# A cross-attention and expert kernel: warm-up transposes, an early gelu table, and new orders on four engines

## The chip, the cores and the metric

The kernel runs on one core of a Trainium2 chip. The metric is the device time of one execution in microseconds (us). The core has TensorE (PE, with its weight loads as PEld), VectorE (DVE), ScalarE (ACT), GpSimd (POOL) and SyncE (SP, which here only starts transfers). Each works through a list of instructions of its own, in order, and stops at a semaphore until another engine or a transfer has raised it.

## The reference

Four sequences of 256 tokens of width 128 go through two layers; each is a gated cross-attention and a gated mixture of experts, both after a layer norm.

```python
# x, ctx: (4, 256, 128)
x = x + tanh(g_xattn[0]) * slots(layernorm(x), ctx)     # 3 iterations; softmax over the slots, then a GRU cell
x = x + tanh(g_ffn[0])   * experts0(layernorm(x))       # 8 experts 128->128, top 2, softmax of the two logits
x = x + tanh(g_xattn[1]) * attention(layernorm(x), ctx) # one head of 64, repeated 16 times before Wo
x = x + tanh(g_ffn[1])   * experts1(layernorm(x))       # 8 experts 128->512->128 with gelu, top 2

def slots(h, ctx):                       # what one iteration does
    q = rmsnorm(h) @ Wq.T
    attn = softmax(q @ k.T * SCALE, axis=-2)
    attn = attn / (attn.sum(-1, keepdims=True) + EPS)
    return gru_cell(attn @ v, h)
```

## The kernel before

The four sequences are numbered s = 0 to 3 and run through the first layer and the attention of the second as four streams, interleaved; sequences 0 and 1 (the first half) are ahead, 2 and 3 (the second half) follow. Everything is kept on the core: weights are loaded once, and the loads are issued by SP in a fixed order, in two halves for x and ctx.

For the last block the two halves are the unit. Half h has 32 units n (8 experts by 4 pieces of the hidden width), numbered 0 to 63 over both halves. A unit is `up(n)` on TensorE (three matmuls of 512 columns, since the product is split in a high and a low part), `gelu(n)` on ScalarE (two activations: `hh`, and the full one into `hx`, which the trace names c_tok), `gelu_low(n)` on VectorE (`hl`, the difference), and `down(n)` on TensorE (three matmuls of 512 columns, two units behind `up`). After four units `gate_output(k)` on VectorE multiplies the expert's output with its gate row `wbc`, and `add_output(k)` on GpSimd adds it to the half's sum `acc`. The gate rows are written to memory and read back by SP in the order `store_gates(0)`, 8 rows, `store_gates(1)`, 4 rows, `store_half(0)`, 4 rows; a row's buffer is one of four. At a half's end `sum_tokens(h)` transposes `acc`, `add_sum(h)` adds it to x, `last_tokens` and `store_sum` do the same with the last expert and write the output tile. In the second half the last expert is done in two pieces, `last_output(0)` and `last_output(1)`.

The order on each engine is written out by hand, as a list of calls at the end of the engine's block; nothing reorders it afterwards. Steps of a stream have names with (s, i), sequence and iteration, or (s, k), sequence and layer norm. GpSimd has, besides small steps such as `slot_rstd(s, i)` (the rsqrt of the slots' mean squares, `rst`) and `norm_rstd(s, k)`, the splitting of the last block's weights in high and low parts (`split_up(e)`, `split_down(e)`), the folding of Wo (`fold_wo`), the high part of the first experts' weights (`we0_high`), and the routing of the first experts (`route_masks`, `route_gates`, `sum_experts`).

TensorE begins with a wait for the identity and goes straight to the first context tile, which it transposes as soon as it has landed:

```python
            pe.wait_ge(id_ready, 1)
            context_columns(0); vec_a_(); slot_query_keys(); slot_keys(0); input_transposes(); state_transposes()
            first_columns(0); first_columns(1); value_gates(); hidden(0, 1); hidden(1, 1); rstd_rows(0, 1)
```

The load of ScalarE's activation table isn't in the source. It stands before the first activation whose function the loaded table doesn't have: at the start, before the first `gelu(0)`, before `attn_exps(2)` and again before the gelu behind it.

Of the kernel before, what the change touches and what calls it, by code (L numbers as in the profile page):

```python
# [5 lines left out]
def flamingo_gated_two_layer_kernel(  # L6
# [56 lines left out]
    with ctx:  # L63
# [9 lines left out]
        inv_d = sb("inv_d", [P, 1])  # L73
        iota8 = sb("iota8", [P, NE])
# [205 lines left out]
        LAG = 2  # L280

# [107 lines left out]
        def _(pool):  # L389
# [126 lines left out]
            split_down(5); norm_rstd(0, 1); norm_rstd(1, 1); route_masks(0); route_gates(0); route_masks(1)  # L516
            route_gates(1); sum_experts(0, 0); sum_experts(1, 0); sum_experts(0, 1); slot_rstd(2, 3)
            sum_experts(1, 1); norm_rstd(0, 2); norm_rstd(1, 2); slot_rstd(3, 3); split_up(6); split_down(6)
            split_up(7); norm_rstd(0, 3); norm_rstd(1, 3); norm_rstd(2, 1); norm_rstd(3, 1); route_masks(2)
            route_gates(2); add_output(1); sum_experts(2, 0); route_masks(3); route_gates(3); sum_experts(2, 1)  # L520
            sum_experts(3, 0); norm_rstd(2, 2); sum_experts(3, 1); norm_rstd(3, 2); add_output(2); add_output(3)
            split_down(7); add_output(4); norm_rstd(2, 3); norm_rstd(3, 3); add_output(5); add_output(6)
            add_output(9); add_output(10); add_output(11); add_output(12); add_output(13); add_output(14)

        @block.scalar
        def _(act):
# [158 lines left out]

            def gelu(n):
# [10 lines left out]
            context_columns(0); context_squares(0); slot_keys(0); input_weights(); state_weights(); first_slots(0)  # L697
            first_slots(1); value_gates(); hidden(0, 1); hidden(1, 1); rstd_rows(0, 1); rstd_rows(1, 1)
            context_squares(1); context_columns(1); exps(0, 1); vectors(); slot_values(0, 1); attn_weights()
# [23 lines left out]
            for n in range(3, 6):  # L723
                gelu(n)
# [3 lines left out]
            for n in range(14, 17):  # L728
                gelu(n)
            normalise(2, 2); gelu(17); query_columns(2); gelu(18); normalise(3, 2); gelu(19); query_columns(3)  # L730
            gelu(20); attn_exps(2); attn_exps(3); gelu(21); weight_columns(2); weight_columns(3)
            for n in range(22, 26):
                gelu(n)
            normalise(2, 3); gelu(26); normalise(3, 3); norm_high(2, 3); norm_high(3, 3)
            for n in range(27, 31):
                gelu(n)
# [778 lines left out]
```

## Time and profile before

| | |
|---|---|
| time, median of 3 runs | 221.6 us (221.39 to 222.69) |
| the profiled execution's own time | 221.58 us |
| its span, first to last instruction | 219.6 us |
| TensorE busy | 202.1 us, 92% of the span |
| ScalarE busy | 169.3 us, 77% |
| VectorE busy | 167.0 us, 76% |
| GpSimd busy | 102.5 us, 47% |
| granted TensorE clock, mean | 0.992 |

The time of an execution is the span and some 2 us around it. Matmuls overlap, and the end of each is modelled, so a busy TensorE is not one at its peak; what counts are the starts of its rows. Rows say when an instruction began, how long it took, and in brackets how long its engine had stood idle before it and what ended that.

### The profile page before, as it was taken

The numbers are of one execution on the slowest core, as the hardware profiler recorded it, in microseconds if no ns is written. First come the engines' busy times: TensorE is split into PE (matmuls) and PEld (weight loads), VectorE is DVE, ScalarE is ACT, GpSimd is POOL, SyncE is SP. The second block draws the span as 40 slices with busy tenths as digits, with TensorE's granted clock in tenths as the row PEclk, the third lists the DMA queues.
The fourth block names the chain that finished last, engine by engine and source line by source line (L and its number), as shares of the span: only waits on it lengthen the run. The fifth ranks groups of instructions, "written<-read, shape, count | busy, mean of one in ns | idle before, by whom it ended". The sixth has DMA issues, their size and how long they took to land.

```text
span 219.6 us, 3600 instructions
## 1 busy us (share of the span) xinstructions
PE 202.1 (92%) x1061; PEld 163.0 (74%) x1061; DVE 167.0 (76%) x537; ACT 169.3 (77%) x403; POOL 102.5 (47%) x148
## 2 busy tenths in 40 slices
PE   1999999999988969988999999987999999999993
PEld 1588889998868848875888777766875878888871
DVE  2656776996899797788998779845979647866664
ACT  2597789798656585969788688898887897999980
POOL 3642969869952996720044974352412003333330
PEclk9999999999999996999999999999999999999999
DMA  4795314211210000000024201010000410270001
GB/s 124 198 190 188 116 50 138 56 49 48 97 51 0 1 0 0 4 0 0 3 72 154 65 1 51 0 48 0 0 3 0 140 54 1 66 177 0 0 0 48
DMA packets 15352, 12.05 MB, mean 55 GB/s; under 512 B 1694, under 2 KB 12246, under 8 KB 15334
## 3 DMA queue, kind: packets, MB, share of 16 engines
q1 hardware_dynamic: 15334, 11.84, 19.0%
q8 instruction: 8, 0.13, 0.3%
q14 instruction: 10, 0.08, 0.1%
HBM read 11.28 MB, written 0.56 MB: 54 GB/s over the span
## 4 chain that ended last, share of the span: by engine, by line
PE 67%; DVE 16%; POOL 6%; ACT 4%; issue 3%; DMA 2%; ACTq 0%; SPq 0%; DVEq 0%; POOLq 0%
PE PS L1411 16%; PE PS L1137 6%; PE PS L1138 6%; PE PS L1139 6%; PE PS L1132 5%; PE PS L1233 5%; PE PS L1258 4%; POOL q L491 3%; DVE hl L1011 2%; PE PS L1250 2%; PE PS L1218 2%; PE PS L1251 2%; PE PS L1268 2%; DMA c_tok<-in_ctx 2%; PE PS L1270 1%
## 5 line engine op out<-in xcount | busy, mean ns | idle before, releaser
L1011 DVE TENSOR_TENSOR hl<-c_tok,hh 128x512 fp32r<-128x512 f32 x64 | 47.6, 745 | 19.1 <-ACT c_tok L695 18.6
L692 ACT ACTIVATE hh<-PS,vec 128x512 fp32r<-128x512 f32 x64 | 44.2, 690 | 10.8 <-PE PS L1139 6.7
L695 ACT ACTIVATE c_tok<-PS,vec 128x512 f32<-128x512 f32 x64 | 43.9, 685 | 0.0
L510 POOL TENSOR_TENSOR late<-late 128x512 f32<-128x512 f32 x12 | 18.1, 1512 | 48.4 <-DVE late L1024 48.4
L1137 PE MATMUL PS<-xh,w1h 128*128 128x512 f32 x64 | 26.5, 414 | 2.5 <-ACT c_tok L695 1.9
L1411 PE MATMUL PS<-hh,w2h 128*128 128x512 f32 x64 | 26.8, 419 | 0.7 <-DVE hl L1011 0.6
L471 POOL TENSOR_TENSOR rs<-ve,neg_half 128x2 f32<-128x2 f32 x12 | 10.2, 846 | 35.5 <-DVE ve L895 35.4
L1138 PE MATMUL PS<-xl,w1h 128*128 128x512 f32 x64 | 25.3, 395 | 0.0
L1139 PE MATMUL PS<-xh,w1l 128*128 128x512 f32 x64 | 25.3, 395 | 0.0
L1411 PE MATMUL PS<-hh,w2l 128*128 128x512 f32 x64 | 25.3, 395 | 0.0
L1411 PE MATMUL PS<-hl,w2h 128*128 128x512 f32 x64 | 25.1, 392 | 0.0
L1137 PEld LDWEIGHTS PS<-xh,w1h 128*128 128x128 f32 x64 | 12.0, 188 | 5.6 <-ACT c_tok L695 2.3
L1411 PEld LDWEIGHTS PS<-hh,w2h 128*128 128x128 f32 x64 | 12.0, 188 | 5.2 <-DVE hl L1011 2.5
L1411 PEld LDWEIGHTS PS<-hh,w2l 128*128 128x128 f32 x64 | 12.0, 188 | 2.9
L1139 PEld LDWEIGHTS PS<-xh,w1l 128*128 128x128 f32 x64 | 12.0, 188 | 2.9
L1138 PEld LDWEIGHTS PS<-xl,w1h 128*128 128x128 f32 x64 | 12.1, 188 | 2.4
L1411 PEld LDWEIGHTS PS<-hl,w2h 128*128 128x128 f32 x64 | 12.1, 189 | 2.1
L1233 PE MATMUL PS<-slots,kqT 128*128 128x256 f32 x48 | 13.1, 401 | 0.0
L1258 PE MATMUL PS<-pv,E 128*128 128x129 f32 x96 | 12.7, 277 | 0.0
L1268 PE MATMUL PS<-xh,gxwh 128*128 128x256 f32 x36 | 11.7, 325 | 1.1 <-DVE xl L850 1.0
L828 DVE CUSTOM_DVE_ANT_0 E<-PS,zz,crs 128x256 f32<-128x256 f32 x24 | 10.7, 481 | 2.3 <-PE PS L1233 2.2
L599 ACT ACTIVATE E<-E,neg_max 128x256 f32<-128x256 f32 x24 | 11.9, 501 | 0.5 <-DVE neg_max L832 0.4
(232 smaller groups left out, 527.6 us busy)
## 6 DMA issues: line engine op xcount, KB each, us to landing
wbc<-gates_dram SPq DMA_DIRECT2D x16, 256.0 KB, 3.5
w1r<-in_L_ffn_W SPq DMA_DIRECT2D x8, 256.0 KB, 2.6
w2r<-in_L_ffn_W SPq DMA_DIRECT2D x8, 256.0 KB, 3.0
x_tok<-in_x SPq DMA_DIRECT2D x2, 256.0 KB, 3.4
c_tok<-in_ctx SPq DMA_DIRECT2D x2, 256.0 KB, 3.7
late<-in_L_xattn_Wo SPq DMA_DIRECT2D x1, 512.0 KB, 5.9
wbc<-in_L_ffn_We SPq DMA_DIRECT2D x1, 512.0 KB, 6.1
out_x<-pn_tok SPq DMA_DIRECT2D x1, 256.0 KB, 2.5
```

Of the source, the lines that this page charges most:

```text
L510: pool.tensor_tensor(acc[:, half_cols(h)], acc[:, half_cols(h)], yg[k % 2], ALU.add).then_inc(y1_added, 1)
L599: last = act.activation(E[:, t, :], E[:, t, :], ACT.Exp, bias=neg_max[:, t:t + 1], accum_out=row_sum[:, t:t + 1])
L692: act.activation(hh[n % NH][:, :], up_bank(n), ACT.Gelu, bias=b)
L695: act.activation(hx[n % 2], up_bank(n), ACT.Gelu, bias=b).then_inc(gelu_ready, 1)
L1011: dve.tensor_tensor(hl[n % NH][:, :], hx[n % 2], hh[n % NH][:, :].bitcast(f32), ALU.subtract).then_inc(hl_ready, 1)
L1137: pe.matmul(bank, xhi, whi, start=True, stop=False)
L1138: pe.matmul(bank, xhi, wlo, start=False, stop=False)
L1139: return pe.matmul(bank, xlo, whi, start=False, stop=True)
L1233: last = pe.matmul(SC(s)[:, m * S:(m + 1) * S], kqT[:, t * P:(t + 1) * P], slots[:, cols(s)], start=True, stop=True)
L1258: last = pe.matmul(SC(s)[:, kt * (D + 1):(kt + 1) * (D + 1)], E[:, t, kt * P:(kt + 1) * P], pv[:, t, :], start=(m == 0), stop=(m == MT - 1))
L1268: pe.matmul(bank, gxwh[:, w], xh[:, cols(s)], start=start, stop=False)
L1411: last = pe.matmul(down_bank(k), w[:, e, c, :], x[n % NH][:, :], start=start, stop=stop)
```

## The change

Four things change. TensorE does 14 transposes of the identity into a PSUM bank that nothing reads, before its first real work. ScalarE gets one activation of a single column with the gelu function, ahead of the last GRU steps of sequences 2 and 3. In the output sums of the second half nothing moves to another engine: they remain on GpSimd. And the call lists of GpSimd, ScalarE, VectorE and TensorE are written in another order. SP's list is as it was.

```diff
+        gelu_col = sb("gelu_col", [P, 1])
...
+        WARM = 14
...
             first_rstd(0); first_slot_rstd(0); context_rstd(0); first_rstd(1); context_rstd(1); first_slot_rstd(1)
-            split_up(0); split_down(0); split_up(1); slot_rstd(0, 2); slot_rstd(1, 2); split_down(1); split_up(2)
-            split_down(2); split_up(3); fold_wo(); slot_rstd(0, 3); split_down(3); slot_rstd(1, 3); slot_rstd(2, 2)
-            split_up(4); split_down(4); gate_low(); half_gate(); slot_rstd(3, 2); we0_high(); split_up(5); we0_low()
...
-            route_gates(2); add_output(1); sum_experts(2, 0); route_masks(3); route_gates(3); sum_experts(2, 1)
-            sum_experts(3, 0); norm_rstd(2, 2); sum_experts(3, 1); norm_rstd(3, 2); add_output(2); add_output(3)
...
+            we0_high(); split_up(0); split_down(0); split_up(1); slot_rstd(0, 2); slot_rstd(1, 2); fold_wo()
+            split_down(1); split_up(2); split_down(2); split_up(3); slot_rstd(2, 2); slot_rstd(0, 3); half_gate()
+            slot_rstd(1, 3); split_down(3); split_up(4); slot_rstd(3, 2); we0_low(); split_down(4); split_up(5)
...
+            route_masks(2); route_gates(2); sum_experts(2, 0); route_masks(3); route_gates(3); sum_experts(2, 1)
+            sum_experts(3, 0); norm_rstd(2, 2); sum_experts(3, 1); norm_rstd(3, 2); add_output(1); add_output(2)
...
+            def load_gelu():
+
+                act.wait_ge(consts, 4)
+                act.activation(gelu_col[:, :], inv_d[:, :], ACT.Gelu)
...
-            weight_columns(0); attn_exps(1); exps(3, 3); slot_values(3, 3); update_columns(2, 3); weight_columns(1)
-            normalise(0, 3); reset_gate(2, 3); update_columns(3, 3); norm_high(0, 3); update_gate(2, 3)
-            normalise(1, 3); reset_gate(3, 3); norm_high(1, 3); candidate(2, 3); update_gate(3, 3); gelu(0)
...
+            weight_columns(0); attn_exps(1); exps(3, 3); weight_columns(1); update_columns(2, 3); slot_values(3, 3)
+            load_gelu(); reset_gate(2, 3); normalise(0, 3); update_gate(2, 3); normalise(1, 3); update_columns(3, 3)
+            candidate(2, 3); norm_high(0, 3); norm_high(1, 3); reset_gate(3, 3); attn_keys(2); gelu(0)
...
-            route_top(1); candidate(2, 2); route_index(1); keep_slots(2, 2); reset_state(3, 2); add_experts(0, 0)
-            new_part(2, 2); candidate(3, 2); new_slots(2, 2); add_experts(1, 0); add_experts(0, 1); keep_slots(3, 2)
...
+            route_top(1); route_index(1); add_experts(0, 0); reset_state(3, 2); new_slots(2, 2); candidate(3, 2)
+            keep_slots(3, 2); add_experts(1, 0); add_experts(0, 1); add_experts(1, 1); mean_squares(2, 3)
...
-            router_top(1); gelu_low(29); gate_output(6); gelu_low(30); router_gates(1); gelu_low(31); gelu_low(32)
-            gate_columns(1)
...
+            router_gates(1); gelu_low(32); gelu_low(33); gate_columns(1); gate_output(6)
...
-            add_sum(0); gelu_low(44); gate_output(10); gelu_low(45); store_sum(0)
...
+            gate_output(11); gelu_low(49); store_sum(0)
...
-            add_sum(1); last_output(0); last_output(1); store_sum(0, 1); store_sum(1, 1)
+            last_output(0); add_sum(1); last_output(1); store_sum(0, 1); store_sum(1, 1)
...
+            def warm_up():
+
+                for _ in range(WARM // MT):
+                    transposes(PS[:, 3, :], lambda j: ident[:, :], MT)
...
             pe.wait_ge(id_ready, 1)
-            context_columns(0); vec_a_(); slot_query_keys(); slot_keys(0); input_transposes(); state_transposes()
-            first_columns(0); first_columns(1); value_gates(); hidden(0, 1); hidden(1, 1); rstd_rows(0, 1)
...
+            warm_up()
+            context_columns(0); vec_a_(); slot_query_keys(); state_transposes(); input_transposes(); slot_keys(0)
+            first_columns(0); value_gates(); first_columns(1); hidden(0, 1); rstd_rows(0, 1); hidden(1, 1)
...
-            sum_tokens(1); down(62); down(63); last_tokens(0, 1); last_tokens(1, 1)
+            down(62); down(63); sum_tokens(1); last_tokens(0, 1); last_tokens(1, 1)
```

On TensorE, at the start of the program, these instructions stood in a row before (PS is PSUM, ident the identity, c_tok the context, mq the projection of the keys, wih and whh the GRU's weights, tok the normalised x):

```order
L1132 MATMUL PS<-ident,c_tok 128x128 x4
L1143 MATMUL PS<-ident,rows_a 128x8
L1147 MATMUL PS<-wq,wk 128x128
L1176 MATMUL PS<-ctxT,mq 128x512
L1132 MATMUL PS<-ident,wih 128x128 x3
L1132 MATMUL PS<-ident,whh 128x128 x3
L1132 MATMUL PS<-ident,tok 128x128 x4
L1163 MATMUL PS<-wihT,wv 128x384
```

and now these:

```order
L1141 MATMUL PS<-ident 128x128 x14
L1141 MATMUL PS<-ident,c_tok 128x128 x4
L1157 MATMUL PS<-ident,rows_a 128x8
L1161 MATMUL PS<-wq,wk 128x128
L1141 MATMUL PS<-ident,whh 128x128 x3
L1141 MATMUL PS<-ident,wih 128x128 x3
L1190 MATMUL PS<-ctxT,mq 128x512
L1141 MATMUL PS<-ident,tok 128x128 x2
L1177 MATMUL PS<-wihT,wv 128x384
```

The 14 transposes are new, and the 512-column product moves behind the transposes of whh and wih.

On ScalarE, before the first gelu (hh), these stood in a row before (L617 is reset_gate, L622 update_gate, L627 the candidate, L644 normalise, L649 norm_high):

```order
L644 ACTIVATE tok<-x_tok,nmr,rs 128x128
L617 ACTIVATE PS<-PS,b_gate 128x256
L649 ACTIVATE xh<-PS 128x256
L627 ACTIVATE cand<-cand,vec_a 128x256
L622 ACTIVATE PS<-PS,b_gate 128x256
L692 ACT_TABLE_LOAD
L692 ACTIVATE hh<-PS,vec 128x512
```

and now these, some places earlier (the same steps are L620, L625, L630, L647 and L652 there):

```order
L611 ACTIVATE pv<-pn_tok,pv 128x128 x2
L692 ACT_TABLE_LOAD
L692 ACTIVATE gelu_col<-inv_d 128x1
L620 ACTIVATE PS<-PS,b_gate 128x256
L647 ACTIVATE tok<-x_tok,nmr,rs 128x128
```

The table load goes ahead of reset_gate(2, 3) and of both normalise steps.

On VectorE, in the second half, these stood in a row before (x_tok is add_sum(0), pn_tok store_sum(0), late a gate_output, the last one here gate_output(12)):

```order
L1040 TENSOR_TENSOR x_tok<-PS,x_tok 128x512
L1011 TENSOR_TENSOR hl<-c_tok,hh 128x512
L1024 SCALAR_TENSOR_TENSOR late<-PS,vec,wbc 128x512
L1011 TENSOR_TENSOR hl<-c_tok,hh 128x512
L1048 TENSOR_TENSOR pn_tok<-PS,x_tok 128x512
L1011 TENSOR_TENSOR hl<-c_tok,hh 128x512 x3
L1024 SCALAR_TENSOR_TENSOR late<-PS,vec,wbc 128x512
L1011 TENSOR_TENSOR hl<-c_tok,hh 128x512 x4
L1024 SCALAR_TENSOR_TENSOR late<-PS,vec,wbc 128x512
```

and now these, up to the same gate_output(12):

```order
L1018 TENSOR_TENSOR hl<-c_tok,hh 128x512 x4
L1031 SCALAR_TENSOR_TENSOR late<-PS,vec,wbc 128x512
L1018 TENSOR_TENSOR hl<-c_tok,hh 128x512
L1055 TENSOR_TENSOR pn_tok<-PS,x_tok 128x512
L1018 TENSOR_TENSOR hl<-c_tok,hh 128x512 x3
L1031 SCALAR_TENSOR_TENSOR late<-PS,vec,wbc 128x512
```

store_sum(0) stands one gate_output closer to gate_output(12): three units ahead of it, where there were seven and another gate_output.

## Rows read from the trace of the kernel before

**Rows 1.** Busy time by stretch: us, then PE, PEld, DVE, ACT, POOL, clock.

```profile
14.50:60.00 45.50, 45.28 (x298) 39.76 (x298) 35.50 (x141) 36.81 (x119) 34.20 (x41) 1.00 0.34 99
60.00:100.50 40.50, 35.29 (x215) 29.34 (x213) 34.84 (x148) 27.78 (x87) 23.60 (x44) 0.96 0.03 8
100.50:135.00 34.50, 33.66 (x161) 26.12 (x161) 30.25 (x101) 28.70 (x61) 16.05 (x30) 1.00 0.16 48
135.00:169.10 34.10, 31.74 (x153) 24.49 (x153) 26.63 (x71) 29.69 (x56) 11.12 (x10) 1.00 0.05 16
169.10:215.30 46.20, 46.10 (x202) 36.47 (x201) 31.84 (x45) 38.78 (x62) 10.04 (x6) 1.00 0.18 52
```

**Rows 2.** Timeline of TensorE, first 18 us: start, duration, engine, line, out<-in [idle before].

```profile
4.79 1.08 PE L1132 MATMUL PS<-ident,c_tok 128*128 128x128 f32 x4 [4.79 <-DMA c_tok<-in_ctx]
...
7.32 2.08 PE L1176 MATMUL PS<-ctxT,mq 128*128 128x512 f32 x2 [0.52 <-DVE mq L757]
...
14.46 0.66 PE L1132 MATMUL PS<-ident,c_tok 128*128 128x128 f32 x4
...
17.01 1.02 PE L1176 MATMUL PS<-ctxT,mq 128*128 128x512 f32 x2
```

**Rows 3.** Timeline of GpSimd: the identity.

```profile
1.17 0.29 POOL L393 TENSOR_SCALAR_AFFINE_SELECT ident<-ident 128x128 f32<-128x128 f32 x1 [0.20 <-POOL ident L390]
```

**Rows 4.** Chain of waits that ended last: ten transposes of TensorE.

```profile
9.40 1.99 PE PS L1132 x10
```

**Rows 5.** Timeline of VectorE: the first score reduction.

```profile
14.47 0.48 DVE L828 CUSTOM_DVE_ANT_0 E<-PS,zz,crs 128x256 f32<-128x256 f32 x1 [1.04 <-PE PS L1233]
```

**Rows 6.** Timeline of ScalarE: reset_gate(2, 3), the table load, the first gelu.

```profile
96.37 0.45 ACT L617 ACTIVATE PS<-PS,b_gate 128x256 f32<-128x256 f32 x1 [1.16 <-PE PS L1270]
...
100.64 1.28 ACT L692 ACT_TABLE_LOAD   x1
101.94 0.69 ACT L692 ACTIVATE hh<-PS,vec 128x512 fp32r<-128x512 f32 x1
```

**Rows 7.** Timeline of GpSimd: add_output(1).

```profile
121.39 1.29 POOL L510 TENSOR_TENSOR late<-late 128x512 f32<-128x512 f32 x1
```

**Rows 8.** Timeline of VectorE: the first of add_experts(1, 0).

```profile
76.57 0.35 DVE L948 SCALAR_TENSOR_TENSOR x_tok<-PS,gw,x_tok 128x128 f32<-128x128 f32 x1 [0.64 <-POOL gw L503]
```

**Rows 9.** Timeline of VectorE: gelu_low(30).

```profile
164.96 1.83 DVE L1011 TENSOR_TENSOR hl<-c_tok,hh 128x512 fp32r<-128x512 f32 x1
```

**Rows 10.** Timeline of VectorE: store_sum(0), gelu_low(49), gate_output(12).

```profile
189.09 0.68 DVE L1048 TENSOR_TENSOR pn_tok<-PS,x_tok 128x512 f32<-128x512 f32 x1
...
194.07 0.68 DVE L1011 TENSOR_TENSOR hl<-c_tok,hh 128x512 fp32r<-128x512 f32 x1
...
198.97 0.75 DVE L1024 SCALAR_TENSOR_TENSOR late<-PS,vec,wbc 128x512 f32<-128x512 f32 x1
```

**Rows 11.** SP's timeline: the gate rows behind the first half's output.

```profile
190.23 1.49 SPq L366 DMA_DIRECT2D wbc<-gates_dram  x3
```

**Rows 12.** Landings of gate rows: the one issued at 190.23, then all 16.

```profile
DMA to landing us min/median/max: 4.9/4.9/4.9
...
DMA to landing us min/median/max: 3.0/3.5/5.2
```

**Rows 13.** Timeline of TensorE: down(53).

```profile
200.87 0.40 PE L1411 MATMUL PS<-hh,w2h 128*128 128x512 f32 x1
```

**Rows 14.** Timeline from 212.5: sum_tokens(1), add_sum(1), the two last_output.

```profile
212.81 0.63 PE L1132 MATMUL PS<-ident,late 128*128 128x128 f32 x4
...
214.16 0.68 DVE L1040 TENSOR_TENSOR x_tok<-PS,x_tok 128x512 f32<-128x512 f32 x1
...
215.30 0.88 DVE L1035 SCALAR_TENSOR_TENSOR late<-PS,vec,wbc 128x256 f32<-128x256 f32 x2 [0.46 <-PE PS L1411]
```

**Rows 15.** Timeline of GpSimd: slot_rstd(0, 3) and slot_rstd(2, 2).

```profile
44.47 0.70 POOL L467 TENSOR_TENSOR rst<-mse,neg_half 128x2 f32<-128x2 f32 x1 [1.15 <-DVE mse L818]
...
49.30 0.70 POOL L467 TENSOR_TENSOR rst<-mse,neg_half 128x2 f32<-128x2 f32 x1 [1.00 <-DVE mse L818]
```

More of the change, by code:

```diff
@@ L519, in _ @@
[L519 to L523 removed]
+            sum_experts(1, 1); norm_rstd(0, 2); norm_rstd(1, 2); slot_rstd(3, 3); split_down(5); split_up(6)
@@ L525, in _ @@
+            add_output(14)
         @block.scalar
@@ L729, in _ @@
+            for n in range(15, 20):
                 gelu(n)
[L730 to L735, printed above, removed]
+            query_columns(2); gelu(20); normalise(3, 2); gelu(21); query_columns(3); gelu(22); attn_exps(2)
@@ L736, in _ @@
+            attn_exps(3); gelu(23); weight_columns(3); gelu(24); weight_columns(2); gelu(25); gelu(26)
+            normalise(3, 3); gelu(27); normalise(2, 3); norm_high(3, 3); gelu(28); norm_high(2, 3)
+            for n in range(29, 32):
                 gelu(n)
             router_tanh(1)
-            for n in range(31, 64):
+            for n in range(32, 64):
                 gelu(n)
@@ L1109, in _ @@
-            for n in range(41, 44):
+            add_sum(0); gelu_low(37); gate_output(7)
+            for n in range(38, 41):
                 gelu_low(n)
-            add_sum(0); gelu_low(44); gate_output(10); gelu_low(45); store_sum(0)
-            for n in range(46, 49):
+            gate_output(8); gelu_low(41); gate_output(9)
+            for n in range(42, 45):
                 gelu_low(n)
-            gate_output(11)
-            for n in range(49, 53):
+            gate_output(10)
+            for n in range(45, 49):
+                gelu_low(n)
@@ L1116, in _ @@
+            gate_output(11); gelu_low(49); store_sum(0)
+            for n in range(50, 53):
                 gelu_low(n)
@@ L1471, in _ @@
+            up(28); norm_columns(3, 3); down(26); up(29); norm_columns(2, 3); down(27); up(30); router(1); down(28)
+            up(31); router_tokens(1); down(29); up(32); down(30); up(33); down(31); up(34); gate_columns(1); down(32)
+            up(35); down(33); up(36); down(34); up(37); sum_tokens(0); down(35)
+            for n in range(38, 42):
                 up(n)
                 down(n - LAG)
-            up(27); norm_columns(2, 3); down(25); norm_columns(3, 3); up(28); down(26); router(1); up(29); down(27)
@@ L1474, in _ @@
-            router_tokens(1)
-            for n in range(30, 33):
-                up(n)
-                down(n - LAG)
-            up(33); gate_columns(1); down(31)
-            for n in range(34, 42):
-                up(n)
-                down(n - LAG)
-            last_tokens(0); up(42); sum_tokens(0); down(40)
+            up(42); last_tokens(0); down(40)
             for n in range(43, 64):
```

220 lines of the change are left out of this document (110 added, 110 removed).

## The prediction

> **What bounds the kernel now.** I read the stages first, then each stage's waits. In the busy time by stretch [rows 1] TensorE is the engine to follow. From 14.5 to 60 it is busy 45.28 of 45.5 us and from 169.1 to 215.3 it is busy 46.10 of 46.2, so in these two stretches only fewer or shorter matmuls help, or an earlier start. From 60 to 100.5 it stands 40.5 - 35.29 = 5.2 us, and from 100.5 to 135 another 0.8. VectorE is busy 34.84 of the 40.5 us from 60 to 100.5, so what TensorE waits for there comes out of VectorE's and GpSimd's queues. Before 14.5 the time goes into the first load and into matmuls that run slowly: the same four transposes of c_tok take 1.08 us at 4.79 and 0.66 at 14.46, the same 512-column product 2.08 us at 7.32 and 1.02 at 17.01 [rows 2]. That is a factor of two, 1.2 against 2.4 GHz. The column of the granted clock reads 1.00 throughout there, so at the start it is the durations that tell. Ahead of the slow rows TensorE had done nothing.
>
> **The sum** is made against the profiled execution's own 221.58 us (span 219.6), which is the median of the three runs within 0.02.
>
> **Warm-up transposes.** They add 14 transposes that wait for nothing but ident, ready at 1.17 + 0.29 = 1.46 us [rows 3]. At the slow rate ten transposes take 1.99 us in the chain of waits [rows 4], so 14 take 2.8 and are over at 4.3, ahead of the load that TensorE waits for until 4.79 [rows 2]. That load covers them; without the cover they would cost 2.8. At the 0.27 us apiece of the first four rows (1.08 / 4) they would end at 5.2 and push everything by 0.45. If the clock is up by the time that the load lands, the four transposes give back 0.42, the 512-column product 1.06, and ten transposes at 0.11 instead of 0.20 another 0.9: 2.4 together. The new order also puts the 512-column product behind the transposes of whh and wih, which fills TensorE's wait for the projection of the keys, some 0.3. The two together end at the row that opens the first iteration, the score reduction that waits for TensorE until 14.47 [rows 5]. From there TensorE is full up to 60, so nearly all of it is kept. Ends: +0.45 and -2.7. I take -2.3, since nothing else in the first 60 us stands long enough to eat it.
>
> **The one-column gelu.** The table load of 1.28 us stands between up(0) and the first gelu, at 100.64; the gelu follows at 101.94 [rows 6]. TensorE was not stopped by it, having up(1) and the router to do, so at most the 0.5 us by which ScalarE was behind up(0) comes back, and perhaps nothing. The load goes in front of reset_gate(2, 3), where ScalarE waited 1.16 us for TensorE until 96.37 [rows 6]. That hole covers all but 0.12 of it. Queued behind it are reset_gate, normalise(0, 3) and normalise(1, 3), for which norm_columns waits. Ends: -0.5 and +0.12; I take -0.2.
>
> The Trainium skill, ScalarE: Activation LUTs, section What ACT_TABLE_LOAD costs, gives a switch 1.38 us of drain besides 1.28 of loading. The trace does not agree: the gelu starts 0.02 us after the load's end. By the page the hole would be overrun by 1.5 us instead of 0.12, and the sum would be 1.4 us higher.
>
> **GpSimd in the middle.** add_output(1) took 1.29 us at 121.39 between the gates of sequence 2 and its expert sums [rows 7], and the whole run of GpSimd there lies on the chain that ended last. Now it comes after norm_rstd(3, 2). Stream 2 also begins its second layer earlier than stream 3, so that their two routings meet less on GpSimd. Nothing needs add_output(1) soon: sum_tokens(0) now comes after up(37). TensorE had only some such waits to lose here (0.8 us up to 135, then 34.1 - 31.74 = 2.4 up to 169.1 [rows 1]), so the ends are 0 and -1.3. I take -1.0, near the row.
>
> **Orders from 60 to 100.5.** VectorE stood 0.64 us until 76.57 for the gates of sequence 1 [rows 8]; its list now has reset_state(3, 2) and keep_slots(3, 2) in that place (one stood ahead of the gates of sequence 0, the other behind add_experts(0, 1)). Ends: 0, and the 5.2 us that TensorE stands in the whole stretch. I take -0.6, the row's own hole. we0_high moves from between two splits into the time when GpSimd waits for the first weights and is hidden there; I give it nothing.
>
> **Router of the second half.** The subtraction for down(30) took 1.83 us at 164.96 [rows 9] and not 0.69, right behind gate_output(6), whose add_output(6) had begun on GpSimd. Now gate_output(6) stands behind gate_columns(1), and the router's steps don't queue behind the slow row. Ends 0 and -1.1, the excess; I take -0.4, since add_output(6) meets another subtraction instead.
>
> **store_sum(0), a cost.** It moves from behind gelu_low(45) to behind gelu_low(49). It ended at 189.77 before [rows 10], and SP, in order, then sent the output and three gate rows, the first at 190.23 [rows 11]; that one landed 4.9 us after its issue [rows 12], at 195.1, and gate_output(12) wanted it at 198.97 [rows 10]. Behind gelu_low(49), which starts at 194.07, store_sum(0) ends near 195.35, the whole queue shifts by 5.6 us, and the gates land at 200.7. gate_output(12) then waits 1.7 us, and behind it on VectorE stands gelu_low(53). down(53) needs that at 200.87 [rows 13] and had about 0.5 us in hand (198.97 + 0.75 + 0.68 = 200.4). So TensorE stands 1.2 us in a stretch in which it makes up nothing. A landing in 3.0 us instead (the fastest gates in the trace; these were four that shared the queues with the output) would make it 0, one in 5.2 makes it 1.5. I take +1.2, the landing of the very row.
>
> **The last sums.** sum_tokens(1) ran at 212.81 and add_sum(1) at 214.16, in the shadow of down(62) and down(63) [rows 14]. Now sum_tokens(1) follows down(63), and add_sum(1), 0.68 us, stands between the two last_output instructions, whose first began at 215.30. The second one starts later by most of that, and with it the last transposes and the last store. Ends 0 and +0.7; I take +0.6.
>
> Sum: -2.3 - 0.2 - 1.0 - 0.6 - 0.4 + 1.2 + 0.6 = -2.7, which gives 221.58 - 2.7 = **218.9 us**. With each term's spread around it, 216.9 to 220.7.
>
> **Rivals.** *The transposes do not raise the clock.* Then the first term is nothing, the early rows stay at 1.2 GHz, and the time is 218.9 + 2.3 = 221.2. For it: in the trace the rows were still slow at 9.4 though TensorE had been at work since 4.79, part of that time on transposes, with gaps. Against it: the change to short rows came right after the ten transposes at 9.40 [rows 4], so work of that kind does not prevent it. Chance 0.25. The Trainium skill, TensorE: Matmul & The Clock Gate, section Part 4: PE-mode transpose, says that transposes do not count as work for the clock as other matmuls do, and so speaks for this rival; no run here settles it yet.
>
> *The orders fill more of the holes.* TensorE stands 5.2 + 0.8 + 2.4 = 8.4 us between 60 and 169.1 [rows 1]. My terms take 2.0 of these. If half go, 4.2, the time is 218.9 - 2.2 = 216.7. For it: every engine's list is new in this stretch. Against it: VectorE is near full there, and its work does not shrink. Chance 0.20.
>
> *Slower: one stream's rsqrt behind another's.* GpSimd now has slot_rstd(2, 2) ahead of slot_rstd(0, 3). Before, the first ran at 49.30 and the second at 44.47 [rows 15], 4.83 us apart. If stream 2 doesn't come forward, stream 0's third iteration waits for it, and with it rstd_rows, scores and all that follows: 218.9 + 4.8 = 223.7, slower than before. It decides from the point at which mse(2, 2) is written later than mse(0, 3). Against it: TensorE's and VectorE's lists bring stream 2 forward too. Chance 0.08.
>
> **How the numbers follow.** Forecast 0.42, the rivals 0.25, 0.20 and 0.08, and 0.05 for what I don't see. A measurement of this kernel can tell about 1% (2.2 us) from no change, so faster means under 219.4. Two thirds of the forecast's share (0.28), the second rival (0.20) and 0.04 of the rest make 0.52 faster; the other third, the first rival and a little make 0.41 the same; 0.07 slower. The range reaches from the second rival, with its own spread, to just short of the third: 214.8 to 223.0.
>
> **What would show it.** The 512-column product in the first 10 us near 1.0 us, and the first score reduction near 12 instead of 14.5: the warm-up works. A table load ahead of reset_gate(2, 3) and none before the first gelu. GpSimd's sums of sequence 2 right after its gates. A gap of about 1.2 us on TensorE before down(53), with VectorE waiting for wbc. The last add_sum between the last outputs, and last_output(1) about 0.6 us after its old distance from down(63). It is wrong if the first stretch doesn't shorten, or if a wait on rst, absent before, opens between 38 and 50 us.

## The result, and the profile after

The changed kernel takes 221.37 us in the median of 20 executions (219.34 to 223.32), the kernel before 221.77 in 20 (221.35 to 222.82). The ratio is 0.9948 with an interval of 0.9928 to 0.9968, so the change saves 1.1 us (0.7 to 1.6). Predicted were 2.7. Executions of the changed kernel lie 4.0 us apart, those of the kernel before 1.5. The ratio leaves out the four longest executions of the changed kernel (222.83 to 223.32 us) as slow ones, so it shows more than the two medians, which lie 0.4 us apart. The profiled execution is one of the long ones, 222.83 us with a span of 221.0, so it is read for its waits and not for its length.

Busy time by stretch, with the cuts of [rows 1] moved along with the first reduction, up(0) and the last outputs (us, then PE, PEld, DVE, ACT, POOL, clock):

```profile
14.09:60.00 45.91, 45.40 (x302) 40.52 (x302) 35.91 (x139) 37.84 (x122) 31.01 (x36) 1.00 0.31 88
60.00:100.09 40.09, 35.39 (x211) 29.16 (x210) 35.01 (x151) 28.29 (x86) 27.00 (x49) 0.96 0.07 20
...
168.70:214.98 46.28, 44.95 (x197) 35.19 (x195) 31.69 (x44) 38.07 (x60) 11.81 (x7) 1.00 0.20 52
```

From 60 to up(0) TensorE still stands 4.7 us, and the last stretch, which was full, now has 1.3 us of idle TensorE in it.

The start, on TensorE:

```profile
1.51 3.25 PE L1141 MATMUL PS<-ident 128*128 128x128 f32 x14 [1.51 <-POOL ident L395]
4.59 1.11 PE L1141 MATMUL PS<-ident,c_tok 128*128 128x128 f32 x4
...
7.25 0.87 PE L1141 MATMUL PS<-ident,whh 128*128 128x128 f32 x3 [0.62 <-DVE mq L764]
...
8.55 1.91 PE L1190 MATMUL PS<-ctxT,mq 128*128 128x512 f32 x2
```

and the first score reduction, on VectorE:

```profile
14.09 0.48 DVE L835 CUSTOM_DVE_ANT_0 E<-PS,zz,crs 128x256 f32<-128x256 f32 x1 [0.27 <-PE PS L1247]
```

The 14 transposes are hidden by the load (the context's follow at 4.59, and at 4.79 before), but the rows behind them run at 1.2 GHz as before: four transposes take 1.11 us and the 512-column product 1.91 [rows 2]. The first reduction comes 0.38 us earlier than in [rows 5], not 2.3.

The table load, on ScalarE:

```profile
93.63 1.28 ACT L692 ACT_TABLE_LOAD   x1
94.93 0.20 ACT L692 ACTIVATE gelu_col<-inv_d 128x1 f32<-128x1 f32 x1
95.04 0.43 ACT L620 ACTIVATE PS<-PS,b_gate 128x256 f32<-128x256 f32 x1
...
101.07 0.69 ACT L700 ACTIVATE hh<-PS,vec 128x512 fp32r<-128x512 f32 x1 [0.29 <-PE PS L1148]
```

It is where it was forecast, and the first gelu no longer has it in front [rows 6]: it starts 0.98 us behind up(0), and 1.44 before.

GpSimd: the rsqrt for the last iteration of sequence 2, and the sums of sequence 2, where add_output(1) stood [rows 7]:

```profile
79.97 0.73 POOL L469 TENSOR_TENSOR rst<-mse,neg_half 128x2 f32<-128x2 f32 x1
...
119.83 0.73 POOL L482 TENSOR_TENSOR cand<-E 128x256 f32<-128x256 f32 x1 [1.86 <-ACT E L664]
```

In the place of add_output(1) there is now a wait of 1.86 us for ScalarE.

The second half: store_sum(0) and gate_output(12) on VectorE, down(53) on TensorE:

```profile
192.92 0.68 DVE L1055 TENSOR_TENSOR pn_tok<-PS,x_tok 128x512 f32<-128x512 f32 x1
...
198.76 0.75 DVE L1031 SCALAR_TENSOR_TENSOR late<-PS,vec,wbc 128x512 f32<-128x512 f32 x1 [1.62 <-DMA wbc<-gates_dram]
```

```profile
200.16 0.50 PE L1425 MATMUL PS<-hh,w2h 128*128 128x512 f32 x1 [0.87 <-DVE hl L1018]
```

Here the forecast wait stands: gate_output(12) waits 1.62 us for the gate row, and down(53) behind it; in [rows 10, 13] neither waited.

The end, TensorE and VectorE:

```profile
214.78 0.60 PE L1141 MATMUL PS<-ident,late 128*128 128x128 f32 x4
214.98 0.48 DVE L1042 SCALAR_TENSOR_TENSOR late<-PS,vec,wbc 128x256 f32<-128x256 f32 x1 [1.06 <-PE PS L1425]
215.41 0.69 DVE L1047 TENSOR_TENSOR x_tok<-PS,x_tok 128x512 f32<-128x512 f32 x1
...
216.02 0.47 DVE L1042 SCALAR_TENSOR_TENSOR late<-PS,vec,wbc 128x256 f32<-128x256 f32 x1
```

add_sum(1) lies between the two last outputs, which followed each other directly in [rows 14].

The starts of four rows, and the span's end, cut every profile into stages. They are read from the timelines of the kernels named (us):

| kernel | first reduction | up(0) | down(50) | down(63) | end |
|---|---|---|---|---|---|
| before | 14.47 | 100.50 | 196.69 | 214.30 | 219.6 |
| changed | 14.09 | 100.09 | 194.95 | 213.97 | 221.0 |
| e1, changed again | 14.41 | 100.48 | 195.64 | 214.84 | 220.8 |
| e2, store_sum(0) early | 12.33 | 98.40 | 193.57 | 211.16 | 217.8 |
| e3, tail as before | 14.42 | 100.43 | 195.28 | 214.92 | 220.2 |
| e4, no warm-up | 14.77 | 100.85 | 196.00 | 214.84 | 220.6 |
| e5, before with warm-up | 12.44 | 98.75 | 196.51 | 214.11 | 219.4 |
| e7, both mended | 12.60 | 98.32 | 193.15 | 210.76 | 216.0 |
| e9, e7 with 6 transposes | 14.92 | 101.00 | 195.81 | 213.41 | 218.7 |
| e13, e9 with store_sum(0) late | 13.82 | 101.42 | 196.26 | 215.14 | 220.4 |
| e14, e9 with the tail late | 13.93 | 101.60 | 196.45 | 214.06 | 219.9 |
| e16, e9 without the gelu | 15.29 | 101.02 | 196.15 | 213.74 | 219.0 |
| e18, before with add_output(1) late | 15.20 | 100.57 | 196.90 | 214.51 | 219.8 |

By stages the profiled execution of the changed kernel wins 0.38 us up to the first reduction, nothing more up to up(0), and 1.33 us from there to down(50). It loses 1.41 us from down(50) to down(63) and 1.7 us behind it. Of this last loss some 0.6 is the tail. The rest goes with the last store, which took 2.7 us to land in the median of its two transfers and 1.9 in the kernel before; it was 1.9 again in e1, the same kernel, and 2.5 in e2, so it comes and goes with the execution.

The first reduction differs between executions by itself: e18 begins with the same code as the kernel before and has it at 15.20, 0.73 us later. So the 0.38 us are no more than two profiles of one start differ by.

### The profile page after: what moved, and what is told of

The parts are those of the page before. It is cut to its first block, busy times and chain, and to the rows that moved or that the text cites. A ratio compares the mean times of both kernels' runs of the same rounds, so it can differ in the third digit from the quotient of the medians.

```text
span 221.0 us, 3628 instructions
## 1 busy us (share of the span) xinstructions
PE 204.9 (93%) x1075; PEld 165.7 (75%) x1075; DVE 167.4 (76%) x537; ACT 169.2 (77%) x404; POOL 104.2 (47%) x148
## 4 chain that ended last, share of the span: by engine, by line
PE 67%; DVE 15%; ACT 6%; POOL 4%; issue 4%; DMA 2%; ACTq 0%; SPq 0%; DVEq 0%; POOLq 0%
PE PS L1425 15%; PE PS L1146 6%; PE PS L1147 6%; PE PS L1148 6%; PE PS L1141 6%; PE PS L1247 5%; PE PS L1272 3%; POOL q L493 3%; PE PS L1232 2%; DVE hl L1018 2%; DMA wbc<-gates_dram 2%; PE PS L1264 2%; PE PS L1376 2%; PE PS L1282 2%; PE PS L1265 2%
## 5 line engine op out<-in xcount | busy, mean ns | idle before, releaser
L1018 DVE TENSOR_TENSOR hl<-c_tok,hh 128x512 fp32r<-128x512 f32 x64 | 48.9, 767 | 17.7 <-ACT c_tok L703 17.2
L512 POOL TENSOR_TENSOR late<-late 128x512 f32<-128x512 f32 x12 | 19.4, 1619 | 43.3 <-DVE late L1031 43.1
L1425 PE MATMUL PS<-hh,w2h 128*128 128x512 f32 x64 | 27.6, 431 | 1.7 <-DVE hl L1018 1.6
L473 POOL TENSOR_TENSOR rs<-ve,neg_half 128x2 f32<-128x2 f32 x12 | 8.9, 743 | 35.1 <-DVE ve L902 35.1
L1031 DVE SCALAR_TENSOR_TENSOR late<-PS,vec,wbc 128x512 f32<-128x512 f32 x15 | 11.2, 744 | 2.3 <-DMA wbc<-gates_dram 1.6
L1272 PEld LDWEIGHTS PS<-pv,E 128*128 128x128 f32 x96 | 11.7, 191 | 1.3 <-ACT pv L611 1.2
```

Of the source, the lines that this page charges most:

```text
L512: pool.tensor_tensor(acc[:, half_cols(h)], acc[:, half_cols(h)], yg[k % 2], ALU.add).then_inc(y1_added, 1)
L1018: dve.tensor_tensor(hl[n % NH][:, :], hx[n % 2], hh[n % NH][:, :].bitcast(f32), ALU.subtract).then_inc(hl_ready, 1)
L1272: last = pe.matmul(SC(s)[:, kt * (D + 1):(kt + 1) * (D + 1)], E[:, t, kt * P:(kt + 1) * P], pv[:, t, :], start=(m == 0), stop=(m == MT - 1))
L1425: last = pe.matmul(down_bank(k), w[:, e, c, :], x[n % NH][:, :], start=start, stop=stop)
```

## The experiments

All times beside each other; the kernel before, run beside each of them, had medians from 221.62 to 221.91 us:

| run | median us (range, executions) | ratio to before, interval |
|---|---|---|
| e1 | 221.40 (219.95 to 222.92, 12) | 0.9963 [0.9933, 0.9993] |
| e2 | 219.65 (219.17 to 219.83, 6) | 0.9881 [0.9855, 0.9908] |
| e3 | 221.49 (219.71 to 223.62, 12) | 0.9951 [0.9921, 0.998] |
| e4 | 222.70 (222.33 to 224.16, 12) | 1.0031 [1.001, 1.0052] |
| e5 | 221.26 (219.81 to 224.06, 12) | 0.996 [0.9929, 0.999] |
| e6 | 221.36 (220.33 to 224.61, 12) | 0.9984 [0.9955, 1.0012] |
| e7 | 218.47 (218.03 to 221.56, 6) | 0.986 [0.9831, 0.9889] |
| e8 | 218.56 (218.21 to 219.03, 4) | 0.9847 [0.9822, 0.9872] |
| e9 | 220.91 (220.60 to 221.19, 6) | 0.9962 [0.9948, 0.9976] |
| e10 | 218.50 (218.30 to 221.20, 6) | 0.9892 [0.985, 0.9933] |
| e11 | 219.03 (218.68 to 220.76, 6) | 0.9903 [0.9869, 0.9937] |
| e12 | 218.94 (218.03 to 220.21, 6) | 0.987 [0.9843, 0.9897] |
| e13 | 222.00 (221.10 to 222.86, 12) | 1.0006 [0.9983, 1.0029] |
| e14 | 221.85 (221.32 to 222.75, 12) | 1.0005 [0.9985, 1.0025] |
| e15 | 225.39 (225.20 to 226.33, 6) | 1.0168 [1.0132, 1.0205] |
| e16 | 220.99 (220.25 to 222.35, 12) | 0.9953 [0.9926, 0.998] |
| e17 | 218.76 (218.38 to 221.85, 6) | 0.9874 [0.9829, 0.9918] |
| e18 | 221.72 (221.36 to 222.92, 12) | 1.0002 [0.9978, 1.0025] |

**e1, the changed kernel once more.** No edit.

> The changed kernel as it is, for a second profile. Theory A: its real gain is some 1.1 us (ratio near 0.995), and the profiled execution at 222.83 us was late by chance in its last store only (3.1 us from issue to landing where the kernel before took 1.9): the new profile shows about 220.3 us, the same early stretch (first score reduction near 14.1), the same stop before down(53) of about 1 us, and a last store of about 2 us. Theory B: the late end is part of the change: the last store takes 3 us again, with an instruction fetch on the transfer queues beside it.

The ratio repeats. The profile, at 222.59 us, again has a late first reduction and the stop before down(53), now 1.04 us; the last store is back at 1.9 us. So the 222.83 was not made by that store alone, and the expectation of 220.3 missed: long executions belong to this kernel.

**e2, store_sum(0) early.**

```diff
-            gate_output(10)
+            gate_output(10); gelu_low(45); store_sum(0)
...
-            gate_output(11); gelu_low(49); store_sum(0)
+            gate_output(11)
```

> The changed kernel with store_sum(0) back behind gelu_low(45), and nothing else. Theory A (the late output delays the gate rows, gate_output(12) waits for them, and down(53) behind it): the 1.0 us stop before down(53) is gone, and the time is 0.8 to 1.2 us below e1. Theory B (TensorE makes the stop up before the end, since gate_output(13) and the last sums have slack): the stop is gone and the time moves by less than 0.3 us.

store_sum(0) and gate_output(12) on VectorE in e2:

```profile
185.95 0.68 DVE L1055 TENSOR_TENSOR pn_tok<-PS,x_tok 128x512 f32<-128x512 f32 x1
...
195.86 0.75 DVE L1031 SCALAR_TENSOR_TENSOR late<-PS,vec,wbc 128x512 f32<-128x512 f32 x1
```

The wait is gone, and from down(50) to down(63) it takes 17.59 us, against 19.20 in e1. So 1.6 us go that way; theory B falls. The times fell by 1.75, more than theory A allows, but this profile also starts 2.08 us earlier than e1's. The start is the same code, so that part is not store_sum(0)'s; e13 makes the comparison where no profile starts early.

**e3, the last sums as before.**

```diff
-            last_output(0); add_sum(1); last_output(1); ...
+            add_sum(1); last_output(0); last_output(1); ...
...
-            down(62); down(63); sum_tokens(1); ...
+            sum_tokens(1); down(62); down(63); ...
```

> The changed kernel with sum_tokens(1) ahead of down(62) and add_sum(1) ahead of last_output(0), as before. Theory A (add_sum(1) stands in the way of last_output(1)): the time is 0.6 us below e1. Theory B (the transposes of sum_tokens(1) now delay down(62) and down(63) by as much): within 0.2 us of e1.

From down(63) to the end it takes 5.3 us in e3 and 5.9 in e1: the 0.6 of theory A. The medians differ by 0.1 the other way, which shows nothing, since the executions of each spread over 3 to 4 us.

**e4, no warm-up.** The call of warm_up() is taken out of the changed kernel.

> The changed kernel without the 14 warm-up transposes. Theory A (transposes of the identity bring the clock up only a little earlier, 0.4 us at the first score reduction): 0.0 to 0.6 us above e1, and the 512-column product still near 2 us. Theory B (the warm-up is what makes the start fast): 2 us above e1.

1.3 us above e1 in the median: neither 0.6 nor 2. And no execution is under 222.3, where those of the changed kernel begin at 219.3. e4 also shows what the rest of the change does: without the warm-up it is slower than the kernel before, by 0.8 us in the median and by a ratio of 1.0031. In that light the warm-up looked like something that works in some executions and not in others, which the next run tests.

**e5, the warm-up alone in the kernel before.**

```diff
+            def warm_up():
+
+                for _ in range(14 // MT):
+                    transposes(PS[:, 3, :], lambda j: ident[:, :], MT)
...
             pe.wait_ge(id_ready, 1)
+            warm_up()
             context_columns(0); vec_a_(); ...
```

> The kernel before with the 14 warm-up transposes and nothing else. Theory A (the transposes bring the full clock forward in some executions only: rows were fast from 5.8 us in one profile with them and from 10.4 in two others): executions spread over more than 1.5 us, from about 219.3 to 222, with the median 0.7 to 1.7 us below the kernel before. Theory B (transposes do not bring the clock up; the early rise was an accident): median within 0.4 us of the kernel before, and no profile row below 1.5 us for the first 512-column product. Theory C (my prediction): nearly all executions gain 2 us or more.

TensorE's first rows in e5:

```profile
1.51 3.25 PE L1132 MATMUL PS<-ident 128*128 128x128 f32 x14 [1.51 <-POOL ident L393]
4.65 0.66 PE L1132 MATMUL PS<-ident,c_tok 128*128 128x128 f32 x4
...
6.71 1.12 PE L1181 MATMUL PS<-ctxT,mq 128*128 128x512 f32 x2 [0.52 <-DVE mq L757]
```

Behind nothing but transposes the four of the context take 0.66 us, the rate of 2.4 GHz, and the first reduction stands at 12.44, 2.03 us ahead of before. The times spread over 4.2 us with the median 0.6 below before. Theory A holds in its spread and falls 0.1 short of its least median; B and C fall. The profiled execution itself kept little of its start. It is 1.75 us ahead at up(0), but from there to down(50) it takes 97.76 us where before takes 96.19, with the granted clock at 0.90 from 140 to 150 us and 0.93 from 150 to 160 (before has 1.00 in both). Its span is 0.2 us shorter than before's.

**e6, no early gelu.** load_gelu() is taken out of ScalarE's list.

> The changed kernel without the one-column gelu, so that the table load stands before the first gelu again. Theory A (the load was not on the path, since TensorE has other work by then): within 0.3 us of e1. Theory B (the early load saves TensorE a wait behind up(1)): 0.5 us or more above e1, with a new stop of TensorE between up(0) and down(0).

The same median within 0.04 us. This profile has an early start like e2's; from up(0) to down(0) it takes 4.14 us and in e2 3.86, so 0.28 us are behind the load, and down(50) doesn't show them any more (95.1 us behind up(0) in both). Off the path or nearly; e16 comes back to it.

**e7, both costs mended.** The edits of e2 and e3 together.

> The changed kernel with store_sum(0) back behind gelu_low(45) and the last sums back in their old places (e2 and e3 together). If both costs are real and add up: median near 219.2, 2.0 to 2.3 us below the changed kernel, no stop before down(53), and 5.3 us from down(63) to the end. If they don't add: near e2's 219.65.

In the rows they add up: there is no stop before down(53) (17.61 us from down(50) to down(63)), and the end takes 5.3 us. The median is 2.9 us below e1, 0.7 more than was expected. This profile starts early, and five of the six times lie from 218.03 to 219.74; the 0.7 may be more early starts among six executions, which is not shown.

**e8 and e12, a hole filled.** TensorE waits 0.6 us for mq behind slot_query_keys; three transposes go there.

```diff
-            context_columns(0); vec_a_(); slot_query_keys(); state_transposes(); ...
+            context_columns(0); vec_a_(); slot_query_keys()
+            transposes(PS[:, 3, :], lambda j: ident[:, :], 3)
+            state_transposes(); ...
```

> e7 with three more transposes of the identity in the 0.6 us in which TensorE waits for mq behind slot_query_keys. Theory A (an execution gets the early full clock or not depending on that hole): nearly every execution is a fast one, the first 512-column product takes 1.0 us, the times lie within 1.2 us of each other and the median is 0.5 to 1.0 us below e7. Theory B (chance of another kind, which no work in that hole changes): the same spread and median as e7, within 0.3 us.

> The kernel of e8 once more, for the share of early executions. Theory A (the hole behind slot_query_keys decides): all executions but perhaps one early, within 218.0 to 219.3. Theory B (chance of another kind): a third to a half of them at 219.7 or more, as in e7.

e8 looked like theory A in spread and in its product, though not in its median, which is e7's:

```profile
7.92 1.02 PE L1190 MATMUL PS<-ctxT,mq 128*128 128x512 f32 x2
```

e12, the same kernel, ends it. Its TensorE rows:

```profile
6.53 0.85 PE L1141 MATMUL PS<-ident 128*128 128x128 f32 x3
7.35 0.87 PE L1141 MATMUL PS<-ident,whh 128*128 128x128 f32 x3
...
8.66 1.92 PE L1190 MATMUL PS<-ctxT,mq 128*128 128x512 f32 x2
```

There is no hole, and the product still takes 1.92 us. The hole does not decide it.

**e9, six transposes.** e7 with `WARM = 6`.

> e7 with 6 warm-up transposes and not 14, so that TensorE stands from about 2.9 us until the context lands at 4.7. Theory A (an unbroken stretch of work ahead of the hole behind slot_query_keys makes an execution early): with the stretch broken, nearly no execution is early: the 512-column product near 1.9 us, all times 220 us or more, the median 1.5 to 2 us above e7. Theory B (any warm-up work does): the same times as e7, 218.0 to 219.7.

```profile
4.67 1.12 PE L1141 MATMUL PS<-ident,c_tok 128*128 128x128 f32 x4 [1.62 <-DMA c_tok<-in_ctx]
...
8.63 1.91 PE L1190 MATMUL PS<-ctxT,mq 128*128 128x512 f32 x2
```

TensorE stands 1.62 us ahead of the context, the rows are slow, and all six times lie from 220.60 to 221.19, 2.4 us above e7. Some warm-up is not enough. Six transposes are both fewer and leave a stop before the context; which of the two matters, this run does not tell apart.

**e10, plain matmuls.** e7 with eight matmuls of ident with itself in place of the transposes.

> e7 with 8 plain matmuls of the identity with itself, 128 columns, in place of the 14 transposes (0.40 us apiece at the slow rate, so 3.2 us again). Theory A (the kind of work does not matter): a mixture of early and late executions as with the transposes, median within 0.6 us of e7. Theory B (transposes count for less): every execution early, all times below 218.8, and an early profile.

The median is e7's within 0.03, with two executions at 220.37 and 221.20. Theory B falls: plain matmuls do no better than transposes of about the same length (3.78 us in the profile, and 3.25 for the 14 transposes).

**e17, 28 transposes.** e9 with `WARM = 28`.

> e9 with 28 warm-up transposes, which run into the time when the context has landed (7.6 us if all are slow, 4.8 without them). Theory A (the longer the unbroken work, the more executions are early): every execution has the full clock for the first 512-column product (1.0 us), and the times lie within 1.0 us of each other, at 219 to 220.5, since the late start of the real work costs 1 to 2 us. Theory B (it depends on something else): early and late ones are mixed again, with some above 221.5.

Four times from 218.38 to 218.78, and two at 220.95 and 221.85. The profiled one is the longest, and its product took 1.02 us all the same; it lost its time later. From 78 to 92 us its granted clock is 0.76, where e9's is 0.88, and from the first reduction to up(0) it takes 87.7 us, not 86.1. So neither theory is shown: the start was early in the profile, but a long execution can have another cause. Over the whole span the four short executions have a granted clock of 0.999 to 1.000, the two long ones 0.981 and 0.982. The profiled execution's busy time by stretch, with e9's in the next fence, is how to see it (clock is the third number from the right):

```profile
78.00:92.00 14.00, 12.31 (x46) 9.54 (x47) 9.43 (x38) 8.46 (x29) 11.94 (x17) 0.76 0.07 20
```

```profile
78.00:92.00 14.00, 12.05 (x59) 9.34 (x59) 10.66 (x46) 10.10 (x35) 11.92 (x17) 0.88 0.07 20
```

**e13 and e14, the two costs put back on e9**, with six transposes, where none of the five profiles starts early.

> e9 (six transposes, both costs mended, no early executions) with store_sum(0) behind gelu_low(49) again, as in the changed kernel. Theory A (the late gate rows cost the end all of the stop): 1.2 to 1.8 us above e9's 220.9. Theory B (the end makes it up): within 0.3.

> e9 with sum_tokens(1) behind down(63) and add_sum(1) between the last two outputs again. Theory A: 0.5 to 0.7 us above e9. Theory B (the last store takes longer or shorter anyway): within 0.2.

e13 is 1.1 us above e9 in the median, and takes 18.9 us instead of 17.6 from down(50) to down(63). e14 takes 5.8 us from down(63) to the end, e9 5.3: 0.5. Its median is 0.9 above e9's, but its profile also lost 1.6 us from the first reduction to up(0), where its granted clock from 78 to 92 us is 0.76 and e9's 0.88, so the 0.5 of the rows is the better number. e13's profile has the same 0.76 and lost 1.5 us there; it gave back 1.1 by an earlier first reduction.

**e15 and e18, add_output(1).** e15 puts it back in front of sum_experts(2, 0) in e9; e18 moves it alone, in the kernel before.

```diff
-            route_gates(2); add_output(1); sum_experts(2, 0); ... norm_rstd(3, 2); add_output(2)
+            route_gates(2); sum_experts(2, 0); ... norm_rstd(3, 2); add_output(1); add_output(2)
```

> e9 with add_output(1) back between route_gates(2) and sum_experts(2, 0). Theory A (in the changed kernel GpSimd waits 1.8 us for ScalarE at that place, so add_output(1) would fit into a wait): within 0.2 us of e9. Theory B (my prediction, it holds up the sums of sequence 2): 0.7 to 1.3 us above e9.

> The kernel before with add_output(1) moved behind norm_rstd(3, 2) and nothing else. Theory A (my prediction: its 1.29 us stand in the routing, and all that follows gains them): 0.7 to 1.3 us below the kernel before. Theory B (the sums of sequence 2 then wait for ScalarE instead, as in the changed kernel): within 0.3 us of it.

GpSimd's rows at that place, in e15, in e18 and in the kernel before:

```profile
124.39 1.67 POOL L512 TENSOR_TENSOR late<-late 128x512 f32<-128x512 f32 x1 [6.30 <-DVE late L1031]
```

```profile
122.74 0.73 POOL L480 TENSOR_TENSOR cand<-E 128x256 f32<-128x256 f32 x1 [1.25 <-ACT E L661]
```

```profile
122.69 0.73 POOL L480 TENSOR_TENSOR cand<-E 128x256 f32<-128x256 f32 x1
```

Both expectations of e15 missed: 4.5 us. In the new order the routing of sequence 2 comes 3.7 us earlier and VectorE's gate_output(1) 4.2 us later (at 123.57 in e15, at 119.35 before), and GpSimd stands 6.30 us for it. TensorE then stands 4.00 us until 131.42, and behind that its granted clock is 0.51 from 130 to 135 us and 0.80 from 135 to 140, where e9 has 1.00; how the 4.5 us divide between the wait and the clock is not shown. So e15 prices another arrangement, and e18 is the test of the term. In the old order add_output(1) cost nothing: without it GpSimd waits 1.25 us for ScalarE, the sums start at 122.74, and with it they came at 122.69. e18 is theory B, 1.0002.

**e16, no early gelu on e9.**

> e9 without the one-column gelu. Theory A: 0.1 to 0.4 us above e9. Theory B (off the path): within 0.1.

From up(0) to down(50) it takes 95.13 us against 94.81, so 0.3 in the rows; the medians differ by 0.08. Profiles that have the gelu take 94.8 (e7, e9) to 95.2 us (e1, e2) there themselves, so a gain of 0.3 is not shown, and theory B stands by the medians.

**e11, another order from 60 to 100.**

```diff
-            ... sum_experts(0, 1); slot_rstd(2, 3)
+            ... slot_rstd(2, 3); sum_experts(0, 1)
...
-            ... add_experts(0, 1); add_experts(1, 1); mean_squares(2, 3)
+            ... mean_squares(2, 3); add_experts(0, 1); add_experts(1, 1)
```

> e8 with mean_squares(2, 3) of VectorE ahead of add_experts(0, 1) and slot_rstd(2, 3) of GpSimd ahead of sum_experts(0, 1). Theory A (between 71 and 85 us the run of GpSimd without a stop, in the same order in both kernels, is what TensorE waits for, and no other list could shorten it): the rsqrt starts 1.2 us earlier, the stop of TensorE before it shrinks from 1.5 us to 0.3, and 0.5 to 1.2 us are still there at up(0). Theory B (the next thing in the row is as late): the stop moves to the next wait and up(0) is where it was, within 0.2 us.

TensorE in e11, around the rsqrt:

```profile
78.07 0.43 PE L1258 MATMUL PS<-ident,rst 128*128 128x128 f32 x2 [0.26 <-POOL rst L469]
80.67 0.70 PE L1232 MATMUL PS<-slots,whhT 128*128 128x256 f32 x2 [2.16 <-DVE slots L884]
```

The stop for the rsqrt shrank from 1.48 us in e8 to 0.26, and a stop of 2.16 us for the slots of sequence 3 came behind it. up(0) starts at 99.42, in e8 at 98.67. Theory B, and worse than that.

## Why the prediction was wrong, by its own steps

**Warm-up transposes: the first step that failed.** "If the clock is up by the time that the load lands" was the condition, and I took -2.3 for it as if it held in every execution. Where it holds, the gain is near the 2.3 taken: 2.03 us at the first reduction in e5, 2.14 in e2, and the 512-column product at 1.02 to 1.12. Where it does not, it is 0.1 to 0.4, which is within what two profiles of one start differ by. In the 20 profiles of this study the product ran fast in 8 of 12 that had 14 transposes or more (or the eight matmuls): e2, e5 to e8, e10, e11 and e17. It ran fast in none of 8 that had six or none, the kernel before among them (1.59 to 2.08 us there). So the change buys a chance, worth some 1.3 us in the median by e4. Starts 2 us apart on top of the 1.5 us that executions of the kernel before lie apart come near the 4.0 measured; which of the unprofiled executions were early is not on record. The trace of before held no second execution, and I weighed the two outcomes as rivals, not as two outcomes of one kernel. The Trainium skill, TensorE: Matmul & The Clock Gate, section Part 1: The HAM clock gate (the "warmup" mystery), says that the point at which the clock rises differs between runs of the same kernel; these profiles agree, and the sentence would have put part of rival one's chance into the forecast itself.

Two sizes of the term were off besides. The transposes took 3.1 us, from 1.51 to 4.59, and not 2.8, which the load still covered. The 0.3 for the new place of the 512-column product did not come: in the code the transposes of whh wait for the projection of the keys too (`pe.wait_ge(mq_ready, 1)`), so TensorE's wait of 0.52 us in front of the product [rows 2] became one of 0.62 in front of them, at 7.25.

The rival "the transposes do not raise the clock" gave 221.2, which is close to the measured median by luck, since e5 refutes its reason. The Trainium skill, TensorE: Matmul & The Clock Gate, section Part 4: PE-mode transpose, spoke for it. The trace disagrees: in e5 the rate is 2.4 GHz at 4.65 us, behind transposes alone, and e10's plain matmuls gave no more.

**Orders from 60 to 100.5: the second step that failed, -0.6 taken and nothing there.** From the first reduction to up(0) before takes 86.03 us, the changed kernel 86.00 and e1 86.07. GpSimd runs without a stop from the index of sequence 0 to the rsqrt of (2, 3), at 79.97 in the changed kernel and 80.24 before, and TensorE still stops 1.47 us for it, where it stopped 1.20 before. VectorE's hole that I counted did not lie on that path; e11 shows that a stop removed there turns into the next one.

**GpSimd in the middle: -1.0 taken for add_output(1), and by itself it is 0** (e18). Its 1.29 us covered a wait for ScalarE. That mechanism is refuted. Yet from up(0) to down(50) the changed kernel takes 94.86 us and e9 94.81, before 96.19: the three terms for that stretch, 1.6 together, came out as 1.0 (e1) to 1.4. The early gelu, taken at 0.2, gives at most 0.3 of it by e16's rows and 0.1 by the medians. The stop of 0.43 us before the down that followed the slow row of [rows 9] is gone in the changed kernel and in e1, which fits the -0.4 for the router; no run tried that by itself. The rest goes with the routing of sequence 2, whose first step on GpSimd moved from 118.23 to 114.50; that it comes from there is argued from rows and was not tried by itself.

**store_sum(0): right in its mechanism, a little small in size.** +1.2 taken. From down(50) to down(63) the kernels with the late store take 1.2 (e4), 1.3 (e13), 1.6 (e1) and 2.0 us (e3) more than the 17.6 of those without it; the medians of e13 and e9 give 1.1. The wait is the one forecast, at 1.62 us where 1.7 was computed.

**The last sums: right.** +0.6 taken, 0.5 (e14) and 0.6 (e3) measured.

**The rivals.** The orders did not fill half of the holes: from 60 to 168.7 us TensorE still stands 7.4 us, where it stood 8.4 up to 169.1 [rows 1]. slot_rstd(2, 2) did come forward, to 44.47, and slot_rstd(0, 3) followed it at 45.52, 1.05 us later than in [rows 15] and not 4.83; TensorE stayed all but full up to 60, with 0.5 us idle.

Put together with what the runs showed, an execution whose clock comes late has -0.3 - 1.2 + 1.5 + 0.6 = +0.6 us, and one whose clock comes early -2.1 - 1.2 + 1.5 + 0.6 = -1.2. The measured -1.1 and -0.8 (e1) lie near the early end; the medians alone, 0.4 and 0.5 below before, lie further in. The forecast of -2.7 needed an early clock always and, besides, 0.6 from the orders, 0.4 more from the middle, 0.2 more from the start and 0.3 less lost at store_sum(0).

e4 divides the miss. By medians e1 is 0.5 us below before and not 2.7: the warm-up gave 1.3 us (e4 against e1) where 2.3 was taken, and the rest of the change cost 0.8 (e4 against before) where it was to gain 0.4. So the warm-up's chance is a little under half of the miss. The other half fits the orders that brought nothing, the smaller gain from up(0) to down(50), and the larger price of store_sum(0).

**What stays open**: what makes an execution early. Six transposes do not do it and 14 sometimes do (e9 against e7), but whether by their length or by the stop that the six leave is open. Their kind (e10) and the hole behind them (e12) do not decide it, and e17's single profile doesn't settle whether twice the length makes it certain.

**The better kernel** is e7, with store_sum(0) and the last sums where they were: 0.986 of the time before, and faster than the changed kernel, since its interval ends at 0.9889 and that one's begins at 0.9928.

## What to carry to other kernels

Price a warm-up by how often it works, not by what it gives when it works, and read more than one execution before taking the early or the late one for the kernel. An instruction that ends just before the thing its successor waits for anyway costs nothing, however squarely it stands on the chain; ask what the successor would wait for without it. Where a queue serves transfers in order, a store that moves back by one place takes all loads behind it along, and that price could be computed from the rows (1.2 us against 1.1 to 2.0).

## What was not expected of the hardware

TensorE's clock rose behind transposes of the identity alone (four transposes in 0.66 us at 4.65 us in e5). The same kernel got it by the first 512-column product in one execution (e8, 1.02 us) and not in another (e12, 1.92 us). The granted clock from 78 to 92 us differs between executions too: 1.00 in four of the profiles (e7, e10, e16, e18), 0.76 in three (e13, e14, e17) and 0.88 in the others, before and changed among them. Where it was 0.76, the way from the first reduction to up(0) took 87.6 to 87.7 us and not the 86.1 of e9. The last store took 1.9 us to land before, in e1, e3 and e7, and 2.5 to 2.7 in the changed kernel's profile, e2 and e8.
